# First attention: queries turned ahead of the value projections, halves of keys and queries made ahead of the values

**Profile.** The page is one execution under the profiler, slowest core; times in us unless marked ns, Lnnn a source line. Parts: engine busy times, 40 slices in busy tenths (PEclk is TensorE's granted clock), DMA queues, the critical chain, the costliest instruction groups (busy, mean ns, idle before and its releaser), DMA issues. The chain is left out here.

```text
span 2167.4 us, 36704 instructions
## 1 busy us (share of the span) xinstructions
PE 1992.7 (92%) x11876; PEld 1160.7 (54%) x11876; DVE 1527.0 (70%) x3525; ACT 1134.3 (52%) x2340; POOL 764.9 (35%) x1396
## 2 busy tenths in 40 slices
PE   2899999999999946999589999999998998999999
PEld 1455555555555522444466666666775554444444
DVE  7688788888877867999878687687666896221221
ACT  4566656666666765777635445444443686111211
POOL 1465555656565614565133333333333000000000
PEclk8899999999999968999799999999999999999999
DMA  4433543534453352000043434332433640000000
GB/s 179 99 83 88 112 74 74 122 84 84 103 113 73 78 185 93 0 0 0 24 95 63 106 59 105 58 61 55 85 59 59 152 110 27 11 10 20 5 15 19
DMA packets 368321, 153.97 MB, mean 71 GB/s; under 512 B 341984, under 2 KB 344032, under 8 KB 366624
## 3 DMA queue, kind: packets, MB, share of 16 engines
q1 hardware_dynamic: 368016, 151.99, 31.0%
q10 hardware_dynamic: 144, 0.00, 0.0%
HBM read 63.84 MB, written 4.21 MB: 31 GB/s over the span
## 5 line engine op out<-in xcount | busy, mean ns | idle before, releaser
L764 ACT ACTIVATE l0x_probs<-l0x_score,l0x_bias,l0x_gain_q 128x256 f32<-128x256 f32 x256 | 142.0, 564 | 159.7 <-DVE l0x_bias L899 159.2
L764 ACT ACTIVATE l1x_probs<-l1x_masked,l1x_bias 128x256 f32<-128x256 f32 x256 | 127.7, 499 | 147.2 <-DVE l1x_halves L933 89.0
L75 PE MATMUL l1x_proj<-l_xT,l1x_W 128*128 128x256 f16 x1536 | 180.3, 275 | 2.9 <-DVEq L1187 2.9
L75 PE MATMUL l0x_proj<-l_w,all_cT 128*128 128x512 f16 x768 | 178.9, 384 | 2.8 <-DVEq L1187 2.8
L1098 POOL TENSOR_SCALAR l1x_recip_up<-l1x_recip,l1x_mask_now 128x2 f32<-128x2 f32 x128 | 48.9, 382 | 375.1 <-DVE l1x_recip L914 259.2
L75 PE MATMUL l0x_out<-l_w,l0x_oT 128*128 128x512 f16 x768 | 176.7, 380 | 0.0
L75 PE MATMUL l1x_out<-l1x_W,l1x_oT 128*128 128x512 f16 x768 | 171.9, 381 | 0.0
L75 PE MATMUL l0x_proj<-l_w,l_xT 128*128 128x512 f16 x768 | 171.0, 379 | 0.0
L75 PEld LDWEIGHTS l1x_proj<-l_xT,l1x_W 128*128 128x128 f16 x1536 | 151.0, 98 | 35.2 <-issue 3.7
L933 DVE SCALAR_TENSOR_TENSOR l0x_halves<-l0x_probs,l0x_recip_up,l0x_halves 128x256 f16<-128x256 f32 x256 | 112.2, 480 | 48.3 <-POOL l0x_halves L1102 47.3
L1122 POOL TENSOR_TENSOR l0x_root<-l0x_variance,all_minus_half 128x4 f32<-128x4 f32 x128 | 140.7, 1099 | 10.7
(11 more groups left out here) (263 smaller groups left out, 4420.0 us busy)
## 6 DMA issues: line engine op xcount, KB each, us to landing
mid_stage<-in_gu_idxT SPq DMA_DIRECT2D x32, 344.0 KB, 4.9
mid_stage<-in_wq SPq DMA_DIRECT2D x8, 1024.0 KB, 5.9
mid_stage<-in_wo SPq DMA_DIRECT2D x8, 1024.0 KB, 9.3
mid_stage<-in_down_idxT SPq DMA_DIRECT2D x34, 128.0 KB, 2.7
all_x<-in_x SPq DMA_DIRECT2D x4, 1024.0 KB, 15.0
l_xT<-in_out_wT SPq DMA_DIRECT2D x4, 1024.0 KB, 13.7
out_x<-all_x SPq DMA_DIRECT2D x16, 256.0 KB, 2.0
mid_stage<-in_gate_wT SPq DMA_DIRECT2D x3, 1024.0 KB, 5.4
```

The costliest lines, as they stand in the source:

```text
L75: mm = pe.matmul(out, lhs(a, k), rhs(b, k), start=first and n == 0, stop=last and n == len(passes) - 1)
L764: ins = nc.scalar.activation(probs[:, h % 2, qt, :], src, ACT.Exp, bias=bias[:, h, qt:qt + 1], scale=gain_q[:, qt, h:h + 1] if rms else -1 ...
```

**Starting point.**

- time, median of 3 runs: 2169.24 us (2166.88 to 2169.95)
- profiled execution, its own time: 2168.7 us
- profiled execution, span: 2167.4 us
- TensorE matmul (PE), busy: 1992.7 us, 92%
- VectorE (DVE), busy: 1527.0 us, 70%
- ScalarE (ACT), busy: 1134.3 us, 52%
- GpSimd (POOL), busy: 764.9 us, 35%
- from 120 to 400 us: PE, DVE, ACT, POOL busy: 276.14, 231.53, 178.37, 160.68 us
- granted clock of TensorE, 120 to 760 us: 1.00

**Reference program.**

```python
q = (hidden_states @ Wq).reshape(B, Sq, H, D)           # H = 16, D = 128
k = (encoder_hidden_states @ Wk).reshape(B, Skv, H, D)
v = (encoder_hidden_states @ Wv).reshape(B, Skv, H, D)
q = rmsnorm(q, gq)
k = rmsnorm(k, gk)
scores = jnp.einsum('bqhd,bkhd->bhqk', q, k) * scale
attn = jax.nn.softmax(scores, axis=-1)
out = jnp.einsum('bhqk,bkhd->bqhd', attn, v)
return out.reshape(B, Sq, H * D) @ Wo
```

**Modification.** In the first attention alone, TensorE turns both query tiles directly behind the first value product, in front of the two value projections. ScalarE and VectorE make the halves of both keys, then of both query tiles, then of the first value tile; the second value tile comes behind the second attention half. The pieces of the next weights keep their number and shift between these steps. No instruction is added or taken out.

```diff
@@ -725,10 +725,10 @@
                 A(2)
                 A(3)
                 pe_values(pe, i, 0)
+                turn(0)
+                turn(1)
                 A(4)
                 A(5)
-                turn(0)
-                turn(1)
                 pe_values(pe, i, 1)
                 pe_output(pe, i, 0, parB)
                 score(0)
@@ -847,16 +847,15 @@
                 act_attention(act, i, 0)
                 if A:
                     act_k(act, a, 0)
+                    act_k(act, a, 1)
+                    act_qk(act, a, 0)
+                    act_qk(act, a, 1)
                     act_v(act, a, 0)
                 piece(0)
+                act_attention(act, i, 1)
+                if A:
+                    act_v(act, a, 1)
                 piece(1)
-                if A:
-                    act_k(act, a, 1)
-                    act_v(act, a, 1)
-                act_attention(act, i, 1)
-                if A:
-                    act_qk(act, a, 0)
-                    act_qk(act, a, 1)
                 piece(2)
                 piece(3)
                 if A:
@@ -1004,20 +1003,20 @@
                     dve_k(dve, a, 0)
                 prepare(2)
                 if A:
+                    dve_k(dve, a, 1)
+                prepare(3)
+                if A:
+                    dve_qk(dve, a, 0)
+                prepare(4)
+                if A:
+                    dve_qk(dve, a, 1)
                     dve_v(dve, a, 0)
-                prepare(3)
+                prepare(5)
                 piece(0)
-                if A:
-                    dve_k(dve, a, 1)
-                prepare(4)
-                if A:
-                    dve_v(dve, a, 1)
-                prepare(5)
                 dve_attention(dve, i, 1)
                 prepare(6)
                 if A:
-                    dve_qk(dve, a, 0)
-                    dve_qk(dve, a, 1)
+                    dve_v(dve, a, 1)
                 prepare(7)
                 piece(1)
                 dve_output(dve, i, 0, b, parB)
```

More of the change, by code:

```diff
@@ L849, in act_body @@
                     act_k(act, a, 0)
+                    act_k(act, a, 1)
+                    act_qk(act, a, 0)
+                    act_qk(act, a, 1)
                     act_v(act, a, 0)
                 piece(0)
-                piece(1)
-                if A:
-                    act_k(act, a, 1)
-                    act_v(act, a, 1)
                 act_attention(act, i, 1)
                 if A:
-                    act_qk(act, a, 0)
-                    act_qk(act, a, 1)
+                    act_v(act, a, 1)
+                piece(1)
                 piece(2)
@@ L1006, in dve_body @@
                 if A:
-                    dve_v(dve, a, 0)
+                    dve_k(dve, a, 1)
                 prepare(3)
-                piece(0)
                 if A:
-                    dve_k(dve, a, 1)
+                    dve_qk(dve, a, 0)
                 prepare(4)
                 if A:
-                    dve_v(dve, a, 1)
+                    dve_qk(dve, a, 1)
+                    dve_v(dve, a, 0)
                 prepare(5)
+                piece(0)
                 dve_attention(dve, i, 1)
```

**Forecast.** The prediction took TensorE to bound the kernel where the change acts. From 2169.2 us it took 11 us of waits and added 3 us for the turns and 2.5 us for the second attention pair's low half: 2163.7 us, range 2157 to 2171.

**After the run.** About level: a run takes 0.17% less time than it did.

| | before | after |
|---|---|---|
| time, median of 20 runs each | 2169.24 us | 2165.76 us (2162.89 to 2168.6) |
| ratio to before, 95% interval | | 0.9983 (0.9977 to 0.9989) |
| profiled execution, own time / span | 2168.7 / 2167.4 us | 2164.1 / 2162.8 us |
| granted clock of TensorE, mean | 0.971 | 0.971 |

What follows compares the result with a forecast made beforehand.

Steps and rivals of the forecast that it cites:

- likeliest case of the forecast: Whole kernel: faster by over 0.2%, chance 0.57, against 0.28 for within 0.2% and 0.15 for slower by over 0.2%.
- TensorE bounds the bodies: First attention: TensorE does the same matmuls once for each of 31 loop bodies and so bounds the kernel there.
- 0.44 us a body: First attention's loop bodies: 22.09 us each against 21.65 us without waits, so 31 x 0.44 = 13.7 us could be won.
- TensorE was idle almost nowhere else than ahead of the first score products: First attention: most of the 13.7 us was taken to be the first score product's wait for turned keys or queries.
- 11 us of the 13.7 as removed: First score product: keys come 1 us or more earlier, queries over 2 us, which removes 11 us of waits.
- low half of the second attention pair: Output product's last matmuls: this half stands behind both query halves and a value half, costing 0.08 us a body, 2.5 us.
- the first score product also waited for the queries' low halves: First score product: its wait was for the turned keys, largest single one 1.1 us, or for the queries' low half.
- The turns' cost: Directly behind the first value product: turns need the queries' last copy with nothing left for hand-over, 0.1 us a body, 3 us.
- The strongest way to a slower time: VectorE brings that low half a whole operation later in most bodies: 15.5 us lost against 11 won, 2174 us; slower: 0.15.

**Why the prediction was right, and where it was not.**

The change made the kernel 3.5 us faster, 2165.76 us, where 2163.7 us and a range of 2157 to 2171 us were forecast. The likeliest case of the forecast, faster by over 0.2% with a chance of 0.57, did not come: 0.17% lies within 0.2%, which had 0.28. The main cause of the gain is that VectorE's and ScalarE's work was put into a better order for two waits of TensorE at once. Over 30 loop bodies of the first attention, in one profiled execution of each kernel, the wait ahead of the first score products of a body fell from 10.0 to 5.8 us, and the wait at its second output and score products from 2.5 to 0.4 us. The early turns took 2.7 us of it back, and waits beside them 1.3 us. Neither of the two parts that were tried stands alone: with the second keys' move alone the kernel's time was 1.0005 of that before, with the turns alone 1.0049, and with these two together 1.0018, against 0.9983 for the whole change (each ratio is to the kernel before as it ran beside that kernel).

- That TensorE bounds the bodies, and that 0.44 us a body could be won, held: an undisturbed body took 21.65 us, the average 22.09 us before and 21.93 us after. That TensorE was idle almost nowhere else than ahead of the first score products did not hold: 2.5 us lay at the second output and score products.
- "11 us of the 13.7 as removed" is the step that failed. It was put down to the first score products, where the whole wait was 10.0 us in 30 bodies, and there 4.3 us went. Of the 5.8 us left there, 2.9 us lie in bodies in which the keys' transposes took 3.3 to 4.5 us from issue to landing instead of 2.7 to 2.8. Why they land later there was not tried and stays open. 1.6 us lie in four bodies with quick landings. In these the second key tile's transpose was issued only when the row of the first one had ended, 1.2 to 1.3 us after it had begun. The keys are made earlier, by 1.39 us in the body compared, but the transpose began only 0.8 us earlier there. The last 1.3 us are the low half of the second attention pair, below.
- The forecast said that the first score product also waited for the queries' low halves, as the wait's label did. In nearly all bodies it did not: in a body with this label the half that it needs was ready about half a microsecond before even an undisturbed start, while the second keys' low half ended 3.00 us ahead of the matmul both there and in a body labelled with the keys. Only two bodies waited for the queries, 0.14 and 0.13 us. Moving the keys alone cut this wait from 10.0 to 6.8 us.
- What the queries' early halves do was missing from the sum. They take 1.4 us of VectorE's work out of the stretch ahead of the first bias, and the second value half, which the change puts there, brings 0.68 us back. The exponentials behind that bias free the banks that the second score products write. With the keys' move alone these products and the output product ahead of them waited 5.0 us; with the two biases also put ahead of the update of x they waited 0.0 us, and the ratio went from 1.0005 to 0.9991. With the whole change, and only the low query halves put back behind the second attention half, they waited 19.4 us and the ratio was 1.0076: VectorE idles 0.95 us earlier in a body and is late later.
- The turns' cost, forecast as 0.1 us a body or 3 us, is 0.09 us in a body that waits for nothing else: 2.7 us over 30 bodies. Three bodies add waits for a late copy of the queries, up to 0.95 us. With the keys' move alone and the turns in their old place TensorE lost as much in these bodies, to the probabilities' transposes, so this is not shown to be the turns' cost.
- The low half of the second attention pair, forecast as 0.08 us a body or 2.5 us, cost 1.3 us, in two bodies. The strongest way to a slower time, that it comes too late in most bodies, did not come about, since the early turns let ScalarE and VectorE be done in time. With the turns put back behind the value projections it appears, as 0.28 to 0.39 us in half of the bodies, and the gain is gone: the ratio is 0.9998.

So the number was met in part by luck. At the first score products, with that low half counted in, 4.3 us went where 11 - 2.5 = 8.5 us were forecast, and 2.1 us went at products that the forecast did not name. Without these 2.1 us the 30 bodies would have gained 0.8 us instead of 2.9.

The trace splits a DMA in two. In a body with quick landings the issue of a key transpose takes 1.26 to 1.31 us in the queue's row, and it lands 2.8 us after its issue begins; here it is the landing that the matmul waits for. The Trainium skill, "Perfetto Trace Analysis", section "DMA Instruction — HWDGE (DVE, Sync)", says that the profiler's window for such a DMA ends with the sequencer and leaves out the movement of the data; the trace agrees, as 1.5 us lie between the end of the row and the landing.

**What to carry to other kernels.**

Where an engine is nearly always busy, compare the distances between the starts of its groups in bodies that wait and in bodies that don't: they showed 14.7 us of loss here and where it lay. A wait's label names the release that the profile saw last; a distance from a producer's end to the consumer's start that stays the same, 2.97 to 3.01 us in seven waiting bodies here, tells the true one. When one wait is taken away, look for the next chain that ends just behind it: work of a second engine that is moved into its idle time helps only if both chains get shorter.

**What the runs showed that was not expected.**

The landing of one and the same transpose, the keys', varied within one execution, from 2.7 to 4.9 us before the change and from 2.7 to 4.5 us after it. In all eight kernels the landings over 3.4 us lie between about 215 and 455 us. In such a stretch after the change the DMA engines were busier at fewer bytes; what makes the transposes slower there is open. Stretches of the execution after, around a quick and a slow landing (length, then busy us of PE, PEld, DVE, ACT and POOL, granted clock, DMA share, GB/s):

```profile
185.00:189.20 4.20, 4.20 (x28) 2.47 (x26) 4.20 (x8) 4.04 (x8) 2.64 (x4) 1.00 0.55 125
272.00:276.90 4.90, 4.80 (x29) 2.55 (x26) 4.68 (x9) 2.22 (x5) 2.63 (x4) 1.00 0.95 110
```
